# Attention probabilities of heads 0 to 13 turned whole by DMA instead of two thirds by DMA and one third on TensorE

## The chip, the cores and the metric

The program runs on the eight cores of one Trainium2 chip. Every core gets the same instructions and its own data; the cores don't exchange anything. A core has TensorE (PE: matmuls and transposes, with its own weight loads, PEld), VectorE (DVE), ScalarE (ACT), GpSimd (POOL), SyncE (SP, which here only issues DMAs) and 16 DMA engines. The engines run side by side, each through its own list of instructions in order, and meet at semaphores. The metric is the device time in microseconds of the slowest core.

## What is computed

Two batches of 1,024 tokens with 256 features go through a linear attention, a feed-forward layer, a latent attention and a second feed-forward layer, each with a layer norm ahead of it and the residual added. The change lies in the latent attention, which has 16 heads and a causal mask:

```
nkv = rmsnorm(x @ w_ckv);  q, k = from the latents, with a rope part shared by all heads
scores = einsum('bhqd,bhkd->bhqk', q, k) * attn_scale, masked above the diagonal
probs  = softmax(scores, axis=-1)
out    = einsum('bhqk,bhkd->bhqd', probs, v);   y = out @ w_proj
```

A core owns 256 of the 1,024 tokens of its batch as queries and needs all keys that these may see.

## The kernel before

**Tiling.** The 256 queries of a core are two tiles of 128 rows (i = 0 and 1). Tile 1 sees 1,024 keys, tile 0 only 512. The heads are absorbed: a score is a product with the 128 wide latent keys `k_hi`, `k_lo`, and the values are the 64 wide latent `v16`. Every product is made in two or three terms of reduced precision (a high part and the rest), so each operand is split into `_hi` and `_lo`.

**One head.** `query(h)` makes the 256 query columns on PE (5 matmuls); ScalarE copies them (`copy_query`), GpSimd splits them (`split_query`). `scores(h, 1)` is 6 matmuls into a pair of banks, `scores(h, 0)` 3 matmuls into one bank. VectorE takes the minimum (scores are kept negated) with `whole_half` and `masked_half`; ScalarE takes the exponential (`exps`), with the row sum beside it; GpSimd inverts the sum (`invert_sums`).

**Turning the probabilities.** The product with the values needs the probabilities with the keys on the partitions, 12 blocks of 128 x 128 in a head: 8 of tile 1 and 4 of tile 0. Before the change they go two ways.

- Tile 1, heads 0 to 14, by DMA. `probs_rows_hi` (ScalarE, L1544) rounds the 1,024 columns to fp16 rows, `probs_rows_lo` (VectorE, L1387) writes the rest as fp16 rows, and SP issues one DMA transpose for each of the two (L1245) into `p_hi` and `p_lo`. The rows have two buffers, so head h waits for the transposes of head h - 2 (`hi_turned`, `lo_turned`). `p_hi` and `p_lo` have three (`PT = 3`).
- Tile 0 of every head, and tile 1 of head 15, on TensorE. `turn_probs` (L1675) makes 4 fp32 transposes for each group of 4 blocks into a bank; `probs_hi` (ScalarE, L1534) and `probs_lo` (VectorE, L1379) split the bank into fp16.

`values(h, i)` (L1694) makes 3 matmuls for each block, 36 in a head, and `keep_output(h)` (L1394) scales the result into `wide`. The values of a head are made three heads later.

**Order.** All orders are written out by hand. On PE an iteration h is scores(h, 1), values(h - 3), turn_probs(h - 1, 0), scores(h, 0), query(h + 2). On VectorE it is whole_half(h), masked_half(h, 1), probs_rows_lo(h - 1), keep_output(h - 3), masked_half(h, 0), probs_lo(h - 1). On ScalarE it is exps(h, 1), probs_hi(h - 1), copy_query(h + 2), exps(h, 0), probs_rows_hi(h). After iteration 15 PE makes values(13), the turns of head 15, values(14), 14 transposes of the kept outputs, values(15), and then the output projection and the last feed-forward layer. An engine that waits holds up all that stands behind it in its list.

Of the kernel before, what the change touches and what calls it, by code (L numbers as in the profile page):

```python
# [1133 lines left out]
def latent_attention_and_ffn(L):  # L1134
    nc = L.nc
    with ExitStack() as ctx:
# [26 lines left out]
        probs = L.w_proj.rearrange("p h n -> p (h n)")[:, 0:2 * BLOCKS * P].rearrange("p (h n) -> p h n", h=2)  # L1163
# [4 lines left out]
        rows_hi, rows_lo = (L.o[:, n:n + S].bitcast(F16).rearrange("p (h k) -> p h k", h=2)  # L1168
                            for n in (NOWN * H * RKV, NOWN * H * RKV + S))
# [18 lines left out]
        rows_hi_done, rows_lo_done = sem("rows_hi_done"), sem("rows_lo_done")  # L1188
# [19 lines left out]
        s_b = [[L.banks[4].unsqueeze(1)] * 2, [L.pair[0][:, :, :], L.pair[1][:, :, :]]]  # L1208
        q_b = L.banks[5]
        pt_b = [L.banks[0], L.banks[1], L.banks[6]]  # L1210
        o_b = L.banks[7]
# [6 lines left out]
        minus_one, minus_one_set = sb("minus_one", [P, NOWN]), sem("minus_one_set")  # L1218

        LAST = H - 1  # L1220
        on_pe = lambda h: (GROUPS - 1,) if h < LAST else (0, 1, GROUPS - 1)
        counted = lambda h, g: h + 1 + (on_pe(h).index(g) if h == LAST else 0)
        turns = lambda h: 16 * (h // 2 + 1)

# [12 lines left out]
        def _(sp):  # L1237
            for h in range(LAST):
                at = slice(0, TPB)
                if h >= PT:  # L1240
                    sp.wait_ge(pv_done, NOWN * (h - PT + 1))
                for rows, turned, rows_done, signal in ((rows_hi, p_hi, rows_hi_done, hi_turned),
                                                        (rows_lo, p_lo, rows_lo_done, lo_turned)):
                    sp.wait_ge(rows_done, h + 1)
                    sp.dma_start_transpose(turned[:, h % PT, at, :], rows[:, h % 2, :]).then_inc(signal[h % 2], 16)  # L1245
# [72 lines left out]
        def _(dve):  # L1318
# [57 lines left out]
            def probs_lo(h, g):  # L1376
                blocks = slice(g * PER, (g + 1) * PER)
                dve.wait_ge(p_hi_done, counted(h, g))
                nc.vector.tensor_tensor(p_lo[:, h % PT, blocks, :], pt_b[g].rearrange("p (k n) -> p k n", n=P),  # L1379
                                        p_hi[:, h % PT, blocks, :], ALU.subtract).then_inc(p_lo_done, 1)  # L1380

            def probs_rows_lo(h):

                dve.wait_ge(rows_hi_done, h + 1)
                if h >= 2:
                    dve.wait_ge(lo_turned[h % 2], turns(h - 2))
                nc.vector.tensor_tensor(rows_lo[:, h % 2, :], s_b[1][h % 2].rearrange("p a n -> p (a n)"),  # L1387
                                        rows_hi[:, h % 2, :], ALU.subtract
                                        ).then_inc(rows_lo_done, 1)
# [31 lines left out]
            whole_half(0)  # L1421
            latents_lo(TPB - 2)
            latents_lo(TPB - 1)
            masked_half(0, 0)
# [12 lines left out]
            keep_output(H - 3)  # L1437
            for g in on_pe(LAST):
                probs_lo(LAST, g)
            for n in range(NOWN):  # L1440
# [19 lines left out]
        def _(act):  # L1460
# [53 lines left out]
            def exps(h, i):  # L1514
# [3 lines left out]
                if h == 0 and i == 0:  # L1518
                    act.wait_ge(absorbed.c_products, absorbed.NG)
                if h >= 2 and i == 0:  # L1520
                    act.wait_ge(pt_done, h - 1)
                src = s_b[i][h % 2]
                at = slice(first_block[i] * P, (first_block[i] + len(groups_of[i]) * PER) * P)
                dst = src if i == 1 and h < LAST else probs[:, h % 2, at].rearrange("p (a w) -> p a w", w=BANK)
# [4 lines left out]
            def probs_hi(h, g):  # L1529
                blocks = slice(g * PER, (g + 1) * PER)  # L1530
                act.wait_ge(pt_done, counted(h, g))
                if h >= PT:
                    act.wait_ge(pv_done, NOWN * (h - PT + 1))
                nc.scalar.activation(p_hi[:, h % PT, blocks, :], pt_b[g].rearrange("p (k n) -> p k n", n=P), ACT.Copy  # L1534
                                     ).then_inc(p_hi_done, 1)

            def probs_rows_hi(h):

                act.wait_ge(exp_done[1], h + 1)
# [299 lines left out]
```

## Time and profile before

| | us |
|---|---|
| median of 3 runs | 227.72 |
| the 3 runs | 227.27 to 228.36 |
| the profiled execution | 227.97 |
| its span on the slowest core (core 6) | 226.2 |
| PE busy in it | 210.1 (93%) |
| VectorE busy | 156.7 (69%) |
| ScalarE busy | 128.6 (57%) |
| GpSimd busy | 91.9 (41%) |

The span is the time from the first to the last instruction of a core; some 1.8 us of the execution lie outside it. The stage with the change runs from about 130 to 203 us on core 6. Busy shares of the whole span say little about it. Its heads follow each other at an even pace, so it is read by the distance from an instruction to the same instruction of the next head, and by what an engine waits for.

### The profile page before, as it was taken

Reading aid. Unit: us, or ns where it says so; the run is one execution under the profiler, and the core shown is the slowest. Engines: PE = TensorE matmul, PEld = TensorE weight load, DVE = VectorE, ACT = ScalarE, POOL = GpSimd, SP = SyncE. Lnnn points to the kernel's source line nnn. Section 1 sums busy time; section 2 is a strip of 40 time slices with the busy share of each in tenths; the row PEclk is TensorE's granted clock in tenths of the full one; section 3 lists DMA queues with packets and bytes.
Section 4 is the critical chain, followed back from the end, with each engine's and each line's share of the span. In section 5 each row is a group of like instructions: output and inputs, shape, how many; then the busy total and the mean of one; then the engine's idle time right before and its main releaser. Section 6 shows DMA issues by size and latency. Waiting matters only on the chain.

```text
span 226.2 us, 4888 instructions; the slowest of 8 cores (225.0 to 226.2 us)
## 1 busy us (share of the span) xinstructions
PE 210.1 (93%) x1787; PEld 180.8 (80%) x1787; DVE 156.7 (69%) x393; ACT 128.6 (57%) x270; POOL 91.9 (41%) x157
## 2 busy tenths in 40 slices
PE   6769999888999999999999988999999999799994
PEld 6559988686888988887788666888888987699893
DVE  3655321896578365667879679999999999674453
ACT  2532766635534333344375379899899898643351
POOL 4417399443020000900465636775766745102000
PEclk9997999999999999999999999999999999999998
DMA  6979695001993000000000014959969799500001
GB/s 140 271 205 198 122 212 122 2 4 32 313 269 131 0 0 3 0 1 0 4 0 0 3 44 100 135 120 148 91 149 143 83 145 141 116 4 0 3 0 46
DMA packets 54776, 19.80 MB, mean 88 GB/s; under 512 B 44384, under 2 KB 54752, under 8 KB 54752
## 3 DMA queue, kind: packets, MB, share of 16 engines
q1 hardware_dynamic: 54752, 19.49, 44.6%
q8 instruction: 14, 0.23, 0.5%
q14 instruction: 10, 0.08, 0.1%
HBM read 11.36 MB, written 0.26 MB: 51 GB/s over the span
## 4 chain that ended last, share of the span: by engine, by line
DVE 24%; PE 18%; issue 5%; DMA 2%; POOL 1%; ACT 1%; DVEq 0%; POOLq 0%
DVE wide L1387 7%; DVE pair L1371 5%; DVE b_half_min L1362 4%; PE pair L1096 3%; DVE b_p_lo L1379 3%; PE pair L1754 2%; DMA b_p_lo<-wide 2%; PE pair L1611 2%; PE one L759 2%; PE one L1105 2%; PE one L1694 1%; PE pair L772 1%; DVE b_neg_max L1371 1%; DVE wide L1394 1%; PE pair L1600 1%
## 5 line engine op out<-in xcount | busy, mean ns | idle before, releaser
L1660 PE MATMUL pair<-b_kq 128*128 128x512 f32 x144 | 40.3, 405 | 2.2 <-DVE wide L1387 1.8
L1660 PEld LDWEIGHTS pair<-b_kq 128*128 128x128 f32 x144 | 24.7, 189 | 6.7 <-POOL b_kq L1282 1.5
L165 POOL TENSOR_TENSOR ln_var_eps<-ln_mv,eps 128x1 f32<-128x1 f32 (+3 forms) x13 | 2.6, 199 | 57.3 <-DVE ln_mv L158 57.2
L1694 PEld LDWEIGHTS one<-b_v,b_p_hi 128*128 128x128 f16 x384 | 17.4, 98 | 5.3 <-issue 5.3
L1694 PE MATMUL one<-b_v,b_p_hi 128*128 128x64 f16 x384 | 19.1, 193 | 1.4 <-DMA b_p_lo<-wide 1.4
L1525 ACT ACTIVATE pair<-pair,b_neg_max 128x1024 f32<-128x1024 f32 x15 | 16.3, 1088 | 5.8 <-DVE b_neg_max L1371 5.8
L1694 PE MATMUL one<-b_v,b_p_lo 128*128 128x64 f16 x192 | 18.5, 193 | 0.0
L1387 DVE TENSOR_TENSOR wide<-pair,wide 128x1024 f16<-128x1024 f32 x15 | 18.3, 1220 | 0.0
L967 PE MATMUL pair<-f_xt_hi,gu_hi 128*128 128x512 f32 x44 | 17.6, 400 | 0.3 <-ACT f_xt_hi L923 0.3
L930 ACT ACTIVATE f_gate<-pair,gate_s 128x512 f32<-128x512 f32 (+1 forms) x12 | 8.3, 689 | 16.8 <-PE pair L967 16.8
L967 PE MATMUL pair<-f_xt_hi,gu_lo 128*128 128x512 f32 x44 | 17.4, 396 | 0.0
L1694 PEld LDWEIGHTS one<-b_v,b_p_lo 128*128 128x128 f16 x192 | 17.0, 98 | 0.0
L873 DVE SCALAR_TENSOR_TENSOR f_hid<-pair,up_s,f_gate 128x512 f32<-128x512 f32 (+1 forms) x12 | 9.0, 748 | 9.5 <-ACT f_gate L930 9.5
L1544 ACT ACTIVATE wide<-pair 128x1024 f16<-128x1024 f32 x15 | 15.4, 1024 | 0.0
L933 ACT ACTIVATE f_h_hi<-f_hid 128x512 fp32r<-128x512 f32 (+1 forms) x12 | 7.6, 631 | 12.8 <-DVE f_hid L873 12.8
L1371 DVE CUSTOM_DVE_ANT_0 pair<-pair,mask,b_half_min 128x512 f32<-128x512 f32 x16 | 12.1, 759 | 2.7 <-PE pair L1660 0.5
L982 PE MATMUL one<-dn_hi,f_h_hi 128*128 128x256 f32 x48 | 13.5, 287 | 0.1
L967 PE MATMUL pair<-f_xt_lo,gu_hi 128*128 128x512 f32 x44 | 13.5, 395 | 0.0
L1290 POOL TENSOR_TENSOR b_r_sum<-b_row_sum,b_minus_one 128x2 f32<-128x2 f32 x16 | 11.1, 697 | 5.6 <-ACT wide L1525 5.6
L1280 POOL CAST b_kq<-b_q_raw 128x256 fp32r<-128x256 f32 x14 | 5.6, 399 | 19.1 <-ACT b_q_raw L1511 19.1
L982 PE MATMUL one<-dn_lo,f_h_hi 128*128 128x256 f32 x48 | 13.2, 281 | 0.0
L1525 ACT ACTIVATE wide<-pair,b_neg_max 128x512 f32<-128x512 f32 (+1 forms) x17 | 12.1, 711 | 1.0 <-DVE b_neg_max L1371 1.0
(221 smaller groups left out, 625.7 us busy)
## 6 DMA issues: line engine op xcount, KB each, us to landing
wide<-in_w_proj SPq DMA_DIRECT2D x1, 2048.0 KB, 13.7
wide<-in_w_dq_nope_t SPq DMA_DIRECT2D x1, 1536.0 KB, 8.1
x_res<-in_x SPq DMA_DIRECT2D x3, 256.0 KB, 6.6
wide<-in_gate_t SPq DMA_DIRECT2D x2, 320.0 KB, 6.3
wide<-in_up_t SPq DMA_DIRECT2D x2, 320.0 KB, 4.3
wide<-in_down_t SPq DMA_DIRECT2D x1, 640.0 KB, 6.1
w_dk<-in_w_dk_nope_t SPq DMA_DIRECT2D x1, 512.0 KB, 9.6
w_dv<-in_w_dv_t SPq DMA_DIRECT2D x1, 512.0 KB, 11.3
```

The costliest lines, as they stand in the source:

```text
L873: nc.vector.scalar_tensor_tensor(out=hid[rows, t % 2, :], in0=up[rows, :], scalar=L.up_s[rows, t:t + 1], in1=gate[rows, t % 2, :], op0=ALU ...
L930: nc.scalar.activation(gate[to, t % 2, :], g_b[t % 2][rows, :], ACT.Silu, scale=L.gate_s[rows, t:t + 1]).then_inc(gated, 1)
L967: mm = nc.tensor.matmul(dst, wt[:, kk, w], xt[:, kk, chunk(c)], start=(part == 0 and kk == 0 and n == 0), stop=(part == 1 and kk == KD - 1))
L982: mm = nc.tensor.matmul(y_of(i), h[:, t, i * P:(i + 1) * P], w[:, t, :], start=(t == 0 and n == 0 and i % 2 == 0), stop=(t == FT and n == ...
L1290: nc.gpsimd.tensor_tensor(r_sum[:, h % PT, :], row_sum[:, h % PT, :], minus_one[:, :], ALU.pow).then_inc(r_sum_done, 1)
L1362: nc.vector.tensor_reduce(half_min[:, h % 2:h % 2 + 1], s_b[1][h % 2][:, 0, :], AX_X, ALU.min).then_inc(half_min_done, 1)
L1371: nc.vector.tensor_tensor_reduce(out=s, in0=s, in1=L.mask[:, :, :].rearrange("p r n -> p (r n)"), scale=1.0, scalar=half_min[:, h % 2:h % ...
L1387: nc.vector.tensor_tensor(rows_lo[:, h % 2, :], s_b[1][h % 2].rearrange("p a n -> p (a n)"), rows_hi[:, h % 2, :], ALU.subtract).then_inc( ...
L1525: nc.scalar.activation(dst, src, ACT.Exp, scale=-1.0, bias=neg_max[:, h % 2, i:i + 1], accum_out=row_sum[:, h % PT, i:i + 1]).then_inc(exp ...
L1544: nc.scalar.activation(rows_hi[:, h % 2, :], s_b[1][h % 2].rearrange("p a n -> p (a n)"), ACT.Copy).then_inc(rows_hi_done, 1)
L1660: mm = nc.tensor.matmul(s_b[i][h % 2][:, a, :], q[:, h % 2, own], keys[:, a * CH:(a + 1) * CH], start=(n == 0), stop=(n == len(terms) - 1))
L1694: mm = nc.tensor.matmul(dst, pr[:, h % PT, first_block[i] + k, :], v16[:, k, v:v + RKV], start=(k == 0 and n == 0), stop=(k == last and n ...
```

## The change

All 12 blocks of heads 0 to 13 go by DMA: ScalarE and VectorE now write fp16 rows of tile 0 too (`probs_rows_hi(h, 0)`, `probs_rows_lo(h, 0)`), and the two DMA transposes of a head take 12 blocks each. Head 14 (`BY_PE`) stays as it was, 8 blocks by DMA and tile 0 on TensorE; head 15 stays all on TensorE. With that

- `turn_probs`, `probs_hi` and `probs_lo` go for tile 0 of heads 0 to 13;
- the scores of tile 0 get a second bank (bank 6), the exponentials are written in place, and the kept turn of head 14 uses bank 5;
- SP waits for the rows of both tiles before it issues a transpose;
- on PE, values(h - 3) moves from behind scores(h, 1) to behind query(h + 2), and at the end turn_probs(15, 1) is made ahead of values(13);
- on ScalarE, copy_query(h + 2) moves ahead of the rows; on VectorE, keep_output moves to the end of the iteration, and in the first head whole_half(0) moves behind the last two latents_lo.

```
-            for h in range(LAST):
-                at = slice(0, TPB)
+                    sp.wait_ge(rows_done[1], h + 1)
+                    if h < BY_PE:
+                        sp.wait_ge(rows_done[0], h + 1)
+                    n = BLOCKS if h < BY_PE else TPB
+                    sp.dma_start_transpose(turned[:, h % PT, 0:n, :], rows[:, h % 2, 0:n * P]).then_inc(signal[h % 2], 16)
...
+            def probs_rows_lo(h, i):
+                dve.wait_ge(rows_hi_done[i], h + 1)
                 if h >= 2:
                     dve.wait_ge(lo_turned[h % 2], turns(h - 2))
...
                 masked_half(h, 1)
-                probs_rows_lo(h - 1)
+                probs_rows_lo(h - 1, 1)
+                masked_half(h, 0)
+                if h - 1 < BY_PE:
+                    probs_rows_lo(h - 1, 0)
                 if h >= 3:
                     keep_output(h - 3)
-                masked_half(h, 0)
-                probs_lo(h - 1, GROUPS - 1)
...
                     scores(h, 1)
-                    if h >= 3:
-                        values(h - 3, 1)
-                        values(h - 3, 0)
-                    turn_probs(h - 1, 0)
+                    if h > BY_PE:
+                        turn_probs(h - 1, 0)
                     scores(h, 0)
                 if h + 2 < H:
                     query(h + 2)
+                if h >= 3:
+                    values(h - 3, 1)
+                    values(h - 3, 0)
+            turn_probs(LAST, 1)
             values(H - 3, 1)
             values(H - 3, 0)
-            turn_probs(LAST, 1)
             turn_probs(LAST, 0)
             values(H - 2, 1)
```

On SP, the transposes of the first two heads (`wide` holds the rows), before:

```order
L1245 DMA_TRANSPOSE b_p_hi<-wide 128x8x128 [waits b_rows_hi_done]
L1245 DMA_TRANSPOSE b_p_lo<-wide 128x8x128 [waits b_rows_lo_done]
L1245 DMA_TRANSPOSE b_p_hi<-wide 128x8x128 [waits b_rows_hi_done]
L1245 DMA_TRANSPOSE b_p_lo<-wide 128x8x128 [waits b_rows_lo_done]
L1245 DMA_TRANSPOSE b_p_hi<-wide 128x8x128 [waits b_rows_hi_done]
```

and after:

```order
L1253 DMA_TRANSPOSE b_p_hi<-wide 128x12x128 [waits b_rows_hi0_done,b_rows_hi1_done]
L1253 DMA_TRANSPOSE b_p_lo<-wide 128x12x128 [waits b_rows_lo0_done,b_rows_lo1_done]
L1253 DMA_TRANSPOSE b_p_hi<-wide 128x12x128 [waits b_rows_hi0_done,b_rows_hi1_done]
L1253 DMA_TRANSPOSE b_p_lo<-wide 128x12x128 [waits b_rows_lo0_done,b_rows_lo1_done]
L1253 DMA_TRANSPOSE b_p_hi<-wide 128x12x128 [waits b_rows_hi0_done,b_rows_hi1_done]
```

The number of transposes is the same; each holds 12 blocks and waits for the rows of both tiles.

On VectorE, one iteration in the middle of the heads, from the minimum of the whole half to the next one (the two ISA rows are one masked minimum), before:

```order
L1362 TENSOR_REDUCE b_half_min<-pair 128x1
L1371 ISA pair,b_neg_max<-pair,mask,b_half_min 128x512
L1371 ISA b_neg_max 128x1
L1387 TENSOR_TENSOR wide<-pair,wide 128x1024
L1394 TENSOR_TENSOR wide<-one,b_r_sum 128x2x64
L1371 ISA pair,b_neg_max<-pair,mask 128x512
L1371 ISA b_neg_max 128x1
L1379 TENSOR_TENSOR b_p_lo<-one,b_p_hi 128x512
L1362 TENSOR_REDUCE b_half_min<-pair 128x1
```

and after:

```order
L1370 TENSOR_REDUCE b_half_min<-pair 128x1
L1379 ISA pair,b_neg_max<-pair,mask,b_half_min 128x512
L1379 ISA b_neg_max 128x1
L1398 TENSOR_TENSOR wide<-pair,wide 128x1024
L1379 ISA pair,b_neg_max<-pair,mask 128x512
L1379 ISA b_neg_max 128x1
L1398 TENSOR_TENSOR wide<-one,wide 128x512
L1404 TENSOR_TENSOR wide<-one,b_r_sum 128x2x64
L1370 TENSOR_REDUCE b_half_min<-pair 128x1
```

The 512 wide subtraction into `b_p_lo` is replaced by one of the same width into the rows, and the kept output (`b_r_sum`) comes last.

On PE, the end of iteration 14 and the start of iteration 15 after the change (L1709 is values, L1675 scores, L1690 the turn):

```order
L1709 MATMUL one<-b_v,b_p_hi 128x64 x2
L1709 MATMUL one<-b_v,b_p_lo 128x64
L1675 MATMUL pair<-b_kq 128x512 x6
L1690 MATMUL pair<-ident,wide 128x128 x4
L1675 MATMUL one<-b_kq 128x512 x3
L1709 MATMUL one<-b_v,b_p_hi 128x64 x2
```

The turn of head 14 is the only one left among the heads, and the values follow the scores of both tiles.

## Rows read from the trace of the kernel before

**Rows 1.** Timeline of VectorE, heads 2 and 3: start us, duration us, instruction.

```profile
141.36 0.68 DVE L1362 TENSOR_REDUCE b_half_min<-pair 128x1 f32<-128x512 f32 x1
...
145.41 0.68 DVE L1362 TENSOR_REDUCE b_half_min<-pair 128x1 f32<-128x512 f32 x1
```

**Rows 2.** Timeline of VectorE, one later head.

```profile
153.78 0.69 DVE L1362 TENSOR_REDUCE b_half_min<-pair 128x1 f32<-128x512 f32 x1
...
155.29 1.22 DVE L1387 TENSOR_TENSOR wide<-pair,wide 128x1024 f16<-128x1024 f32 x1
...
157.31 0.69 DVE L1379 TENSOR_TENSOR b_p_lo<-one,b_p_hi 128x512 f16<-128x512 f32 x1
157.97 0.69 DVE L1362 TENSOR_REDUCE b_half_min<-pair 128x1 f32<-128x512 f32 x1
```

**Rows 3.** Timeline of PE, one later head, first matmul of each step.

```profile
173.85 1.54 PE L1660 MATMUL pair<-b_kq 128*128 128x512 f32 x6
175.23 0.23 PE L1694 MATMUL one<-b_v,b_p_hi 128*128 128x64 f16 x2
...
176.29 0.64 PE L1675 MATMUL one<-ident,wide 128*128 128x128 f32 x4
176.68 0.94 PE L1660 MATMUL pair<-b_kq 128*128 128x512 f32 x3
...
178.04 1.54 PE L1660 MATMUL pair<-b_kq 128*128 128x512 f32 x6
```

**Rows 4.** Stretches: us, busy PE, PEld, DVE, ACT, POOL; granted clock, DMA share, GB/s.

```profile
160.00:170.00 10.00, 10.00 (x120) 8.69 (x119) 9.71 (x21) 9.00 (x18) 6.48 (x12) 1.00 0.87 133
```

**Rows 5.** Timeline of SP: start us, us that the issue took.

```profile
138.69 1.23 SPq L1245 DMA_TRANSPOSE b_p_hi<-wide  x1
...
159.41 1.23 SPq L1245 DMA_TRANSPOSE b_p_hi<-wide  x1
160.73 1.26 SPq L1245 DMA_TRANSPOSE b_p_lo<-wide  x1
```

**Rows 6.** Stretches around two transposes, columns as in rows 4.

```profile
160.50:161.70 1.20, 1.20 (x9) 1.10 (x8) 1.20 (x5) 1.09 (x4) 0.34 (x1) 1.00 0.97 219
...
162.60:163.95 1.35, 1.35 (x39) 1.30 (x39) 1.21 (x4) 1.02 (x3) 1.35 (x3) 1.00 0.00 0
164.00:167.30 3.30, 3.30 (x34) 2.73 (x32) 3.16 (x7) 3.18 (x7) 1.97 (x4) 1.00 0.89 199
```

**Rows 7.** DMA, 161.7 to 164: queue with packets, MB, share; transfer with us to landing.

```profile
q8 instruction: 1, 0.02, 5.2%
...
b_p_lo<-wide SPq DMA_TRANSPOSE x1, 5.0
```

**Rows 8.** DMA, 164 to 167.4: the next such transfer.

```profile
b_p_lo<-wide SPq DMA_TRANSPOSE x1, 2.8
```

**Rows 9.** DMA queues, 141 to 200: packets, MB, share of 16 engines.

```profile
q1 hardware_dynamic: 28512, 7.08, 87.4%
q8 instruction: 7, 0.11, 1.2%
q14 instruction: 4, 0.03, 0.3%
```

**Rows 10.** Timeline of PE at the end of the heads; in brackets the idle time before.

```profile
193.12 0.94 PE L1660 MATMUL pair<-b_kq 128*128 128x512 f32 x3
195.50 0.22 PE L1694 MATMUL one<-b_v,b_p_hi 128*128 128x64 f16 x2 [1.43 <-DMA b_p_lo<-wide]
...
197.89 0.22 PE L1694 MATMUL one<-b_v,b_p_hi 128*128 128x64 f16 x2
```

**Rows 11.** The chain that ended last, near its end: start us, us.

```profile
190.09 5.28 DMA b_p_lo<-wide
```

**Rows 12.** Timeline of VectorE in the first head.

```profile
126.78 0.68 DVE L1362 TENSOR_REDUCE b_half_min<-pair 128x1 f32<-128x512 f32 x1
127.37 0.54 DVE L1350 TENSOR_TENSOR b_kq<-pair,b_kq 128x128 fp32r<-128x128 f32 x2
```

**Rows 13.** Timeline of PE there.

```profile
127.71 0.96 PE L1660 MATMUL pair<-b_kq 128*128 128x512 f32 x3 [0.43 <-DVE b_kq L1350]
```

More of the change, by code:

```diff
@@ L1187, in latent_attention_and_ffn @@
         pt_done, p_hi_done, p_lo_done = sem("pt_done"), sem("p_hi_done"), sem("p_lo_done")
-        rows_hi_done, rows_lo_done = sem("rows_hi_done"), sem("rows_lo_done")
+        rows_hi_done, rows_lo_done = ([sem(f"rows_{n}{i}_done") for i in range(NOWN)] for n in ("hi", "lo"))
         hi_turned, lo_turned = ([sem(f"{n}{i}_turned") for i in range(2)] for n in ("hi", "lo"))
@@ L1420, in _ @@
                     early_query_lo(0)
-            whole_half(0)
             latents_lo(TPB - 2)
             latents_lo(TPB - 1)
+            whole_half(0)
             masked_half(0, 0)
@@ L1431, in _ @@
                 masked_half(h, 1)
-                probs_rows_lo(h - 1)
+                probs_rows_lo(h - 1, 1)
+                masked_half(h, 0)
+                if h - 1 < BY_PE:
+                    probs_rows_lo(h - 1, 0)
                 if h >= 3:
                     keep_output(h - 3)
-                masked_half(h, 0)
-                probs_lo(h - 1, GROUPS - 1)
-            keep_output(H - 3)
-            for g in on_pe(LAST):
+                if h - 1 == BY_PE:
+                    probs_lo(h - 1, GROUPS - 1)
+            for g in range(GROUPS):
                 probs_lo(LAST, g)
+                if g == 0:
+                    keep_output(H - 3)
             for n in range(NOWN):
@@ L1568, in _ @@
                 for i in (0, 1) if h == 0 else (1, 0):
-                    if h >= 1 and i == 0:
+                    if i == 0 and h > BY_PE:
                         probs_hi(h - 1, GROUPS - 1)
+                    exps(h, i)
+                    if h >= 1 and i == 1 and h < LAST:
                         if h + 2 < H:
                             copy_query(h + 2)
-                    exps(h, i)
+                        probs_rows_hi(h, 1)
                 if h == 0:
                     absorbed.keep_outputs_hi(act, absorbed.NG - 1)
-                if h < LAST:
-                    probs_rows_hi(h)
+                    probs_rows_hi(h, 1)
+                if h < BY_PE:
+                    probs_rows_hi(h, 0)
                 if h == 0:
                     copy_query(2)
-            for g in on_pe(LAST):
+            for g in range(GROUPS):
                 probs_hi(LAST, g)
@@ L1689, in values @@
                 for k in range(last + 1):
[L1690 removed]
+                    if k % PER == 0 and (h == LAST or i == 0 and h >= BY_PE):
                         pe.wait_ge(p_lo_done, counted(h, groups_of[i][k // PER]))
```

73 lines of the change are left out of this document (36 added, 37 removed).

## The prediction, made before the changed kernel ran

> **What bounds the kernel now.** I read the timelines of VectorE and PE over the heads first, then the stretches and the DMA queues, and last the chain of waits at the end of the stage.
>
> The reader should look at the distance between two equal instructions. In the early heads VectorE's minimum comes at 141.36 and 145.41, 4.05 us apart [rows 1]. Later it comes at 153.78 and 157.97, 4.19 us apart [rows 2]. What grew is PE: from head 3 on it makes the values too. Its steps in a later head start at 173.85 (scores of tile 1), 175.23 (values), 176.29 (turn), 176.68 (scores of tile 0 and the query) and again at 178.04 [rows 3]. That is 1.38 + 1.06 + 0.39 + 1.36 = 4.19 us with no gap, and the stretch 160 to 170 shows PE busy for all 10.00 us with the clock granted in full [rows 4]. So PE is the pace, with VectorE 0.14 us a head behind it and ScalarE at 9.00 of 10 us [rows 4].
>
> Then the DMA. A transpose of 8 blocks moves its 0.26 MB in about 1.1 us: the stretch 160.50 to 161.70 holds one, at 219 GB/s over 1.20 us [rows 6]. But from 162.60 to 163.95 the DMA share is 0.00, though a transpose was issued at 160.73 and took until 161.99 to issue [rows 5, 6]. In that stretch one packet of instructions is under way on the eighth queue, and the transpose lands 5.0 us after its issue [rows 7]; the next one of its kind needs 2.8 [rows 8]. So **a fetch of instructions holds up a transpose by 5.0 - 2.8 = 2.2 us**; I take 2.1, since some of it is queueing. Behind it the DMA works off what piled up, from 164.00 to 167.30 at 199 GB/s, 2.5 transposes [rows 6]. At the end of the stage this is on the path: the transpose issued at 190.09 lands 5.28 us later [rows 11], and PE stands for 1.43 us before the values of head 13 [rows 10].
>
> **The change, part by part.**
>
> *PE.* A head loses its 4 transposes: 4.19 - 0.39 = 3.80 us. PE is then no longer the pace.
>
> *VectorE.* The 512 wide subtraction goes from one target to another of the same width and type (0.69 us, [rows 2]), so a head stays at 4.05 us. The changed rows are not in the trace; from both sides: nothing saved, or 0.1 us more or less for a source in SBUF at another place. ScalarE's exchange is alike, one copy of 512 columns for another. At VectorE's pace the stage would gain 0.14 us for each of the 11 heads from 4 to 14: 1.5 us.
>
> *SP.* An issue takes 1.23 to 1.26 us for 8 blocks [rows 5]. For 12 no row exists: between 1.25 (a fixed price) and 1.5 x 1.25 = 1.9. I take 1.9, since the packets come to 1.5 times as many. Two of them are 3.8 us of a head of 4.05: SP keeps up, barely, and each transfer starts up to 0.6 us later.
>
> *DMA.* This is where I see the cost. A transpose of 12 blocks moves 1.5 times the bytes, 1.5 x 1.1 = 1.65 us at the same rate. Per head that is 3.3 us where it was 2.2. The fetches don't go away: from 141 to 200 us there are seven of them on queue 8 and four smaller ones on queue 14 [rows 9]. I charge seven in full, 7 x 2.1 = 14.7 us, and the other four at nothing (at most 0.5 each). Over 14 heads that is 1.05 us a head. So the DMA needs 3.3 + 1.05 = 4.35 us a head against 4.05 of VectorE. **The DMA becomes the bound.** It has slack at first: the values come three heads later, and moving them behind query(h + 2) adds 1.4 us. It runs out, since each stall of 2.1 us takes more than two heads to work off at 0.75 us a head.
>
> *What is queued behind.* A late landing stops PE before values(h - 3), and behind it stand the scores of the next head, for which VectorE waits. It also stops ScalarE and VectorE at the rows of head h + 2, which wait for the same buffer.
>
> *The opening.* whole_half(0) (126.78) no longer stands ahead of the two L1350 at 127.37, for which PE waits 0.43 us [rows 12, 13]. This brings the stage forward by up to 0.6; I take 0.5.
>
> **The sum.** The third transpose (hi of head 1) was issued at 138.69 [rows 5]. Now it waits for the second rows of ScalarE (+0.5), starts after an issue of 1.9, and gains 0.5 at the opening: its transfer starts at 138.7 + 0.5 + 1.9 - 0.5 = 140.6, or a little later, 140.9, since its rows wait for the second exponential. From there 28 transposes are left, 26 of 12 blocks and 2 of 8 (before, 27 of 8 ran from 141 on: 28512 packets [rows 9], 1056 each). 26 x 1.65 = 42.9; 2 x 1.1 = 2.2; stalls 14.7. The end is 140.9 + 42.9 + 2.2 + 14.7 = 200.7, and with 0.2 for the signal 200.9. PE needs this for the values of head 14, which it began at 197.89 [rows 10]. It would now begin at 201.1: **3.2 us later**. All behind it is the same work in the same order. 227.97 (the profiled execution) + 3.2 = 231.2; the median stands 0.25 lower, so 230.9 us, 1.4% slower.
>
> With other prices: issue at 1.25 instead of 1.9 changes nothing, since the DMA is the bound (0.3 us less); stalls at 1.6 instead of 2.1 take off 3.5 us; at 2.4, as the worst landing of 5.28 against 2.8 suggests, they add 2.1.
>
> *A rule against this.* The rate here is 0.26 MB in some 1.1 us, about 240 GB/s [rows 6]. The Trainium skill says otherwise for this case: "TRN2 transpose DMAs are as fast as regular DMAs", with 350 to 400 GB/s expected (Advanced Engine Details and Errata, X-Bar Transpose (TRN2)), while its page DMA: Bandwidth & Descriptors (Latency and other measured facts) has 261 GB/s for a destination that isn't contiguous. By 375 GB/s the 0.39 MB of 12 blocks would take 1.05 us, an estimate from that page, and the DMA would not bind; the row is nearer to the lower figure, so I go by the row.
>
> **The rivals.**
>
> *A. Faster: the DMA hides it.* The pace is VectorE's. It needs stalls of about 1.5 us or less in the loaded queue, or fewer fetches (PE has 56 transposes and their weight loads less to fetch), or a higher rate for the longer transfer. For it: the transfers of before were rarely back to back, and the stretch at 0 GB/s is only 1.35 us of the 2.1 [rows 6]. At 1.35 a stall the DMA would end at 140.9 + 45.1 + 9.5 + 0.2 = 195.7, before PE asks. Gain: 1.5 for the pace and 0.5 for the opening; of the 1.43 us before the values of head 13 nothing, as the turn of head 15 takes its place. 227.7 - 2.0 = 225.7 us. Against it: the landing of 5.0 us.
>
> *B. Even.* Stalls of 1.6 to 1.8 us: the end of the DMA at 197 to 198.6, near the 197.89 of before. 226.6 to 228.9, 227.7 us.
>
> *C. Much slower.* The stops on PE grow so long that its clock falls from 2.4 to 1.2 GHz in places, or SP stands on a full queue. Some 10 us of PE work at half speed would add 5 us or so: 235 us. Against it: the stretches show the clock at 1.00 even where PE waits (1.43 us before the values of head 13).
>
> That the change doesn't do what it says, I rule out: the orders show 12 blocks in each transpose and no turn of tile 0 in heads 0 to 13.
>
> **How the numbers follow.** The forecast (229 to 233 us) has 0.55, A 0.20, B 0.20, C 0.05. About 0.5%, 1.14 us, is what a measurement of this kernel tells from no change. Faster by more than that: 0.20. Within: 0.20. Slower: 0.60. The range leaves out C and the better half of A: 225.9 to 233.0.
>
> **What would show it.** Right: the landing of a transpose grows from 3 us to over 5 in the later heads; PE waits before L1709 for DMA in several heads, 1 to 2 us each; VectorE's distance is 4.05 in heads 3 to 6 and larger later; the queue's stretches show hardly any idle time except at fetches; the values of head 14 begin near 201. Wrong: PE idles a little in every head for VectorE and no landing is waited for (A), or an issue on SP of well over 1.9 us, which would make SP the bound at over 4.05 us a head. The weakest step is the price of a fetch, which I have from landings in a queue that was not full.

## The result, and the profile of the changed kernel

The changed kernel takes 228.34 us (median of 20 runs; 19 lie between 227.03 and 230.10, and one, in a slower state of the chip that is left out of all ratios, is at 247.48), the kernel before 227.38 us in the same session (20 runs). The ratio is 1.0043, with a 95% interval of 1.0025 to 1.0061. That is 1.0 us slower: within the 0.5% that I had set as the bound of no change, but on the slower side of it. I had forecast 230.9 us. The changed kernel ran again on two other chips, at 1.0042 (1.0015 to 1.0069) and 1.0026 (1.0001 to 1.0051).

The profiled execution took 229.72 us. Span and clock of each core:

```profile
core 0: 227.3 us, clock 0.968
core 1: 228.0 us, clock 0.967
core 2: 223.2 us, clock 0.992
core 3: 223.0 us, clock 1.000
core 4: 224.9 us, clock 0.985
core 5: 224.0 us, clock 0.992
core 6: 224.6 us, clock 0.983
core 7: 223.6 us, clock 1.000
```

Before, the eight cores lay between 225.0 and 226.2 us. Now six of them are faster than any core before, and the two that decide are slower. So there are two stories: what the change gains on a core, and what makes some cores lose it.

**The heads.** The timeline of VectorE on core 1, one later head:

```profile
156.59 0.68 DVE L1370 TENSOR_REDUCE b_half_min<-pair 128x1 f32<-128x512 f32 x1
...
158.09 1.22 DVE L1398 TENSOR_TENSOR wide<-pair,wide 128x1024 f16<-128x1024 f32 x1
...
160.63 0.68 DVE L1370 TENSOR_REDUCE b_half_min<-pair 128x1 f32<-128x512 f32 x1
```

A head takes 4.04 us where it took 4.19 [rows 2]; the row in the middle has no bracket, so VectorE doesn't wait for the DMA that reads its buffer. On five of the eight cores neither VectorE nor ScalarE waits for a transpose anywhere in the heads, on the others (0, 2 and 5) once or twice, for 0.2 to 0.6 us. The same stretch of core 1 as in rows 4, with the same columns:

```profile
160.00:170.00 10.00, 9.85 (x111) 8.53 (x110) 9.56 (x20) 9.38 (x18) 7.56 (x14) 1.00 1.12 201
```

The DMA share went from 0.87 to 1.12 and the rate from 133 to 201 GB/s [rows 4]. It carries half as much again and hardly holds the heads up. It is close to doing so: between 145 and 190 us the DMA queue is without a packet for 1.4 to 3.1 us on the eight cores, where it was for 8.5 to 11.7 us before. The issues on SP (start, us that the issue took):

```profile
164.67 1.43 SPq L1253 DMA_TRANSPOSE b_p_lo<-wide  x1
166.21 1.82 SPq L1253 DMA_TRANSPOSE b_p_hi<-wide  x1
...
174.27 2.45 SPq L1253 DMA_TRANSPOSE b_p_hi<-wide  x1
...
191.76 1.27 SPq L1253 DMA_TRANSPOSE b_p_lo<-wide  x1
```

An issue of 12 blocks takes 1.4 us as a rule, and more where a fetch of instructions falls into it (2.45 us) or has just ended (1.82 us).

**The end of the heads.** The timeline of PE on core 1 and, behind the dots, on core 3 (start, us, in brackets the idle time before):

```profile
196.50 0.22 PE L1709 MATMUL one<-b_v,b_p_hi 128*128 128x64 f16 x2 [2.00 <-DMA b_p_lo<-wide]
198.34 2.52 PE L1780 MATMUL pair<-ident,wide 128*128 128x128 f32 x14
...
194.47 0.22 PE L1709 MATMUL one<-b_v,b_p_hi 128*128 128x64 f16 x2 [2.12 <-DMA b_p_lo<-wide]
195.52 1.73 PE L1780 MATMUL pair<-ident,wide 128*128 128x128 f32 x14
```

The first row of each is the values of head 14. Before, they began at 197.89 with no wait, and the wait of 1.43 us stood one head earlier [rows 10]. Now PE stands for about 2 us for the last transpose. What that transpose did, in the DMA queues of core 1 from 192.9 to 195.7 (GB/s in 40 slices; queue, packets, MB, share; us from issue to landing):

```profile
GB/s 7 88 161 227 278 293 274 293 278 293 293 293 282 516 198 106 33 7 0 0 0 0 0 0 0 0 0 0 0 0 4 7 7 7 11 11 7 7 0 0
q1 hardware_dynamic: 1056, 0.26, 42.4%
q8 instruction: 1, 0.02, 2.7%
b_p_lo<-wide SPq DMA_TRANSPOSE x1, 4.6
```

and of the kernel before, core 6, from 195.8 to 197.2:

```profile
q1 hardware_dynamic: 1070, 0.26, 83.7%
b_p_lo<-wide SPq DMA_TRANSPOSE x1, 2.9
```

The reader should see the fetch on queue 8 and the row of zeros behind it. All but a few of the 1056 packets pass at 293 GB/s within some 1.1 us, then nothing for 0.8 us while the fetch is under way, and the stragglers come last. From issue to landing it is 4.6 us instead of 2.9. In this kernel a fetch falls on the last transpose on all eight cores.

**The clock.** Stretches of core 1 just behind this wait, columns as in rows 4, and one of core 3:

```profile
197.00:198.00 1.00, 1.00 (x23) 1.00 (x21) 0.00 (x0) 0.00 (x0) 0.00 (x0) 0.50 0.00 0
...
199.00:200.00 1.00, 1.00 (x7) 1.00 (x6) 0.00 (x0) 0.00 (x0) 0.00 (x0) 0.50 0.00 0
...
198.50:199.50 1.00, 1.00 (x11) 1.00 (x11) 1.00 (x3) 0.00 (x0) 0.00 (x0) 1.00 0.06 16
```

Core 1 was granted half of the clock (1.2 of 2.4 GHz) for some 3 us; core 3, after a wait as long, was not. The 14 transposes of L1780 take 2.52 us on core 1 and 1.73 on core 3. Core 4 fell in the same way. From the start of the values of head 14 to the end it is 223.0 - 194.5 = 28.5 us on core 3, as before (226.2 - 197.9 = 28.3), 224.9 - 195.2 = 29.7 on core 4 and 228.0 - 196.5 = 31.5 on core 1. Core 1, like core 0, also ran at 0.81 of the clock from 207 us on, here core 0:

```profile
212.00:218.00 6.00, 6.00 (x48) 6.00 (x47) 2.83 (x7) 3.16 (x7) 0.00 (x0) 0.81 0.01 3
```

This has its own share in the profiled time. Core 0 was not granted half of the clock anywhere between 130 us and its end, and yet it needs 227.3 - 197.4 = 29.9 us from the values of head 14 on, 1.4 us more than core 3. No other profile has 0.81 at this place. Those of asis, fill, swap and open (below) have it for some 15 us between 25 and 48 us, long ahead of the heads, on two or four cores of the second die. Nothing here shows what brings it on, and nothing ties it to the change.

### The profile page after: what moved, and what is told of

It is laid out like the page before. It is cut to its first block, busy times and chain, and to the rows that moved or that the text cites. A ratio compares the mean times of both kernels' runs of the same rounds, so it can differ in the third digit from the quotient of the medians.

```text
span 228.0 us, 4776 instructions; the slowest of 8 cores (223.0 to 228.0 us)
## 1 busy us (share of the span) xinstructions
PE 209.2 (92%) x1731; PEld 181.5 (80%) x1731; DVE 156.8 (69%) x393; ACT 129.1 (57%) x270; POOL 91.9 (40%) x157
## 4 chain that ended last, share of the span: by engine, by line
PE 22%; DVE 20%; issue 6%; DMA 2%; ACT 1%; DVEq 0%; SPq 0%; ACTq 0%
DVE wide L1398 8%; PE pair L1096 4%; DVE b_half_min L1370 4%; DVE pair L1379 3%; PE pair L1770 3%; PE pair L1626 2%; DMA b_p_lo<-wide 2%; DVE one L1379 2%; PE one L1105 2%; PE one L759 2%; PE one L1709 2%; PE pair L772 1%; DVE b_neg_max L1379 1%; PE one L59 1%; PE pair L1675 1%
## 5 line engine op out<-in xcount | busy, mean ns | idle before, releaser
L1675 PE MATMUL pair<-b_kq 128*128 128x512 f32 x120 | 31.9, 403 | 3.2 <-DVE wide L1398 2.4
L1675 PEld LDWEIGHTS pair<-b_kq 128*128 128x128 f32 x120 | 21.1, 188 | 8.4 <-issue 3.6
L1537 ACT ACTIVATE pair<-pair,b_neg_max 128x1024 f32<-128x1024 f32 (+1 forms) x22 | 21.0, 955 | 3.9 <-DVE b_neg_max L1379 3.8
L1398 DVE TENSOR_TENSOR wide<-pair,wide 128x1024 f16<-128x1024 f32 (+1 forms) x22 | 23.1, 1050 | 0.0
L1709 PE MATMUL one<-b_v,b_p_hi 128*128 128x64 f16 x384 | 19.9, 196 | 2.0 <-DMA b_p_lo<-wide 2.0
L1709 PEld LDWEIGHTS one<-b_v,b_p_hi 128*128 128x128 f16 x384 | 18.2, 100 | 3.3 <-issue 2.8
L1555 ACT ACTIVATE wide<-pair 128x1024 f16<-128x1024 f32 (+1 forms) x22 | 19.4, 887 | 0.2
L1709 PE MATMUL one<-b_v,b_p_lo 128*128 128x64 f16 x192 | 19.3, 196 | 0.0
L1709 PEld LDWEIGHTS one<-b_v,b_p_lo 128*128 128x128 f16 x192 | 17.5, 100 | 0.0
L982 PE MATMUL one<-dn_lo,f_h_hi 128*128 128x256 f32 x48 | 13.2, 281 | 0.0
L174 DVE TENSOR_SCALAR ln_xn<-x_res,ln_mv,ln_rstd 128x256 f32<-128x256 f32 x24 | 11.3, 513 | 2.1 <-POOL ln_rstd L167 2.1
L880 DVE TENSOR_TENSOR f_h_lo<-f_hid,f_h_hi 128x512 fp32r<-128x512 f32 x10 | 8.2, 818 | 6.3 <-ACT f_h_hi L933 6.3
## 6 DMA issues: line engine op xcount, KB each, us to landing
wide<-in_w_proj SPq DMA_DIRECT2D x1, 2048.0 KB, 13.2
```

The costliest lines, as they stand in the source:

```text
L174: L.nc.vector.tensor_scalar(L.xn[:, s, :], L.tile(t), L.mv[:, s, 0:1], L.rstd[:, s:s + 1], ALU.subtract, ALU.mult).then_inc(norm.out, 1)
L982: mm = nc.tensor.matmul(y_of(i), h[:, t, i * P:(i + 1) * P], w[:, t, :], start=(t == 0 and n == 0 and i % 2 == 0), stop=(t == FT and n == ...
L1398: nc.vector.tensor_tensor(rows_lo[:, h % 2, at], s_b[i][h % 2].rearrange("p a n -> p (a n)"), rows_hi[:, h % 2, at], ALU.subtract).then_in ...
L1537: nc.scalar.activation(dst, src, ACT.Exp, scale=-1.0, bias=neg_max[:, h % 2, i:i + 1], accum_out=row_sum[:, h % PT, i:i + 1]).then_inc(exp ...
L1555: nc.scalar.activation(rows_hi[:, h % 2, columns(i)], s_b[i][h % 2].rearrange("p a n -> p (a n)"), ACT.Copy).then_inc(rows_hi_done[i], 1)
L1675: mm = nc.tensor.matmul(s_b[i][h % 2][:, a, :], q[:, h % 2, own], keys[:, a * CH:(a + 1) * CH], start=(n == 0), stop=(n == len(terms) - 1))
```

## The experiments

"Behind X" means that the edit is made to kernel X. Where the numbers below count cores, they come from the stretches of all eight cores of a profiled execution. The theory: the pace is gained, and it is lost behind the last transpose, first as a longer wait of PE, then as half clock behind the wait. The rival is that of my prediction: the DMA binds.

### Does filling the wait bring the gain back? (asis, fill, swap, open)

*asis* is the changed kernel unchanged.

> The changed kernel as it is, once more, beside its variants. What the profile of it showed: VectorE keeps its 4.05 us a head, cores left alone span 223 to 224 us (before: 225 to 226), but PE waits 1.8 to 2.1 us for the last DMA transpose, and after it two of eight cores run at half clock for 3 us. Theory 1 (clock): the slowest core is one whose clock fell; so the spans of the cores should lie from 222 to 228, the short ones with a clock of 0.99 or more. Theory 2 (landing alone): all cores end within 1.5 us of each other. Both: 228.3 us, within 1.

1.0042 (1.0015 to 1.0069). Core 0 fell to 0.50 behind a wait of 2.73 us. Core 5 fell elsewhere, at 136 us, and that was new to me. Its stretches, and the same scores of head 2 on PE there and on core 6, which did not fall:

```profile
135.00:136.00 1.00, 0.42 (x2) 0.41 (x3) 1.00 (x4) 1.00 (x4) 0.92 (x3) 0.97 1.27 290
136.00:137.00 1.00, 1.00 (x4) 0.81 (x3) 0.72 (x4) 1.00 (x2) 0.92 (x3) 0.50 0.26 55
...
135.58 3.87 PE L1675 MATMUL pair<-b_kq 128*128 128x512 f32 x9 [0.84 <-DVE wide L1398]
...
134.37 2.32 PE L1675 MATMUL pair<-b_kq 128*128 128x512 f32 x9 [0.84 <-DVE wide L1398]
```

This fall costs 3.87 - 2.32 = 1.55 us.

*fill*, behind the changed kernel:

```diff
             turn_probs(LAST, 0)
+            keep_busy(L, L.banks[3], 16)
             values(H - 2, 1)
```

> The changed kernel with 16 idle transposes on PE (1.8 us at full clock) between the turn of head 15 and the values of head 14, where PE else waits for the DMA. They are no work of the reference. Theory 1 (the clock falls because PE stands still for 1.8 to 2.1 us): the stretches at 0.50 go, the wait is the same length, 0.8 to 1.5 us faster than the changed kernel, 227 us. Theory 2 (the landing alone costs): the same time as the changed kernel, 228.3. Theory 3 (the lower clock late in the program is a matter of load): the stretch at 0.81 from 207 us on stays or is longer.

0.9992 (0.9971 to 1.0014), against 1.0042 of the same kernel without the 16 idle transposes. They compute nothing and add work to PE. The wait they leave (core 1):

```profile
194.40 0.22 PE L1709 MATMUL one<-b_v,b_p_hi 128*128 128x64 f16 x2 [0.34 <-DMA b_p_lo<-wide]
```

The values of head 14 start no earlier than in the changed kernel (7.6 us behind VectorE's reduction of head 15 on average of the cores, in both), and no core falls behind them. From these values to the end it is 28.1 to 28.5 us on all eight cores. So what fill gains, 0.5%, is the clock.

*swap*, behind the changed kernel: work that has to be done anyway takes the place of the filler.

```diff
-            values(H - 2, 1)
-            values(H - 2, 0)
...
             pe.wait_ge(o_kept, H - HEADS_OF_BLOCK)
             pe.wait_ge(q_copied, H - EARLY)
+            pe.wait_ge(p_lo_done, counted(BY_PE, GROUPS - 1))
             for t in range(NOWN):
...
                 mm.then_inc(ot_done, 1)
+            values(H - 2, 1)
+            values(H - 2, 0)
```

> The changed kernel with the 14 transposes of the kept outputs (1.56 us) ahead of the values of head 14, in the place of most of the wait. Theory 1: no core falls to half clock, and 1.3 to 1.6 us of the wait are used: spans of 221.5 to 224.5, 225.5 to 226.5 us in all, faster than both kernels. Theory 2 (only the wait counts): 1.5 us faster than the changed kernel, 226.8. If the DMA landing weren't what PE waits for, no change: 228.3.

0.9970 (0.9946 to 0.9994): faster than both kernels. The 1.7 us of transposes stand where PE stood.

*open*, behind the kernel **before**: only the first reduction goes behind the last two latents.

```diff
-            whole_half(0)
             latents_lo(TPB - 2)
             latents_lo(TPB - 1)
+            whole_half(0)
             masked_half(0, 0)
```

> The kernel before with one part of the change alone: in the first head the minimum of the whole half goes behind the last two latents_lo on VectorE. By my sum it brings the heads forward by 0.5 us: 226.9 to 227.1 where the kernel before has 227.4. Rival: what VectorE gives PE early, it takes back at the masked minima of head 0, 0.0.

0.9972 (0.9952 to 0.9993). This one line, without the rest, gives the kernel before as much as all of swap does (0.9970 on the same chip), and swap contains it.

### Where does the DMA bind, and does its load make the last wait? (warm, dma8, dup, late)

*warm*, behind swap: fillers at the two waits of PE near 133 us as well.

```diff
                     scores(h, 0)
+                if h == 1:
+                    pe.wait_ge(absorbed.c_lo_done, absorbed.NG)
+                    keep_busy(L, o_b, 8)
                 if h + 2 < H:
                     query(h + 2)
+                if h == 1:
+                    keep_busy(L, o_b, 6)
```

> The swapped order, and beside it 8 transposes of the identity ahead of the query of head 3 and 6 behind it, where TensorE waits 1.02 and 0.83 us around 132 to 134 us (swap, core 3). In the asis, fill and swap runs 7 of 24 cores show the granted clock at 0.50 for some 3 us just behind these two waits. Clock theory: the fills take the idle time and that fall goes on all eight cores, so that the slowest core loses no 1.5 us there: 0.4 to 0.8% under before, up to 0.4% under the swapped order (ratio 0.997 there). Rival (the clock follows load and power, not the idle stretch): the falls stay on some cores, ratio as in the swapped order, 0.997.

0.9974 (0.9948 to 1.0000): nothing gained over swap, which ran on another chip. The falls at 133 to 139 us are gone on all eight cores, as the clock theory had it; elsewhere one core in four had them, so eight cores without one could still be chance. But on cores 3 to 7 VectorE and ScalarE now wait for the DMA four to six times, up to 1.75 us. There the DMA queue is without a packet for only 0.3 to 0.9 us between 145 and 190 us, and a head takes 4.15 to 4.2 us instead of the 4.04 of cores 0 to 2. Several fetches took over 2 us there, where most cores of the changed kernel have 0.9 to 1.8. So with 24 blocks a head the DMA is near its limit, and on these cores at it. That the added instructions moved the fetches to worse places is likely, but not shown. I had not expected this.

*dma8*, behind the changed kernel. The four blocks of tile 0 are turned for the first three heads alone, so this part of the computation is left out:

```diff
-                    n = BLOCKS if h < BY_PE else TPB
+                    n = BLOCKS if h < PT else TPB
```

> From head 3 on the DMA turns 8 blocks instead of 12; the four blocks of tile 0 are left as they were, so this part of the computation is left out. Everything else waits as in the changed kernel. If the DMA load of 12 blocks costs nothing on the way (VectorE sets 4.05 us per head) and only delays the values of head 14: the heads keep 4.05, TensorE's wait ahead of the values of head 14 falls from 2.0 to 1.0 to 1.5 us, the total is 0.5 to 1.0 us under the changed kernel. If the DMA set the pace in the changed kernel, as I predicted (4.35 per head), heads would go from there to 4.05 and the total would fall by 3 us.

1.0011 (0.9986 to 1.0037), and the wait (core 3):

```profile
196.17 0.22 PE L1709 MATMUL one<-b_v,b_p_hi 128*128 128x64 f16 x2 [2.02 <-DMA b_p_lo<-wide]
```

The wait missed what I expected: with a third less to transpose (the queue is empty for 8 to 14 of its 57 us) it is still 1.7 to 2.3 us on all cores, so the load of the queue does not make it. Here too a fetch falls on the last transpose of every core, and four cores fall to half clock behind it. The heads keep 4.05 us (141.18 to 189.78 for 12 on core 5), and the ratio is 0.15 to 0.3% under that of the changed kernel, with intervals that overlap. The rival's 3 us are not there.

*dup*, behind the changed kernel: each head turns 8 blocks a second time into a buffer that nobody reads.

```diff
+                    if turned is p_hi and h < BY_PE:
+                        sp.wait_ge(again_done, 16 * h)
+                        sp.dma_start_transpose(again[:, :, :], rows[:, h % 2, 0:TPB * P]).then_inc(again_done, 16)
...
                     act.wait_ge(hi_turned[h % 2], turns(h - 2))
+                    act.wait_ge(again_done, 16 * min(h - 1, BY_PE))
```

> A third transpose of 8 blocks per head, into a buffer nobody reads: 32 blocks per head instead of 24. By the price I predicted (0.135 us per block, stalls of 2.1 us, 14.7 us in a stage) a head would take the DMA 4.4 + 1.05 = 5.4 us and the stage would be some 14 us longer. By what the trace of the changed kernel shows (12 blocks in 1.40 us in a loaded queue, stalls 10.5 us in all, 0.75 a head) it is 3.73 + 0.8 = 4.5 us, the stage 0.45 x 13 = 6 us longer. If SyncE's issue is the bound (1.4 + 1.4 + 1.25 = 4.05 us and the stalls with it) 8 us longer.

243.92 us, 1.0692 (1.0646 to 1.0738). VectorE and SP of core 5:

```profile
169.31 0.68 DVE L1374 TENSOR_REDUCE b_half_min<-pair 128x1 f32<-128x512 f32 x1
172.90 1.22 DVE L1402 TENSOR_TENSOR wide<-pair,wide 128x1024 f16<-128x1024 f32 x1 [1.94 <-DMA b_p_lo<-wide]
175.44 0.68 DVE L1374 TENSOR_REDUCE b_half_min<-pair 128x1 f32<-128x512 f32 x1
...
157.62 3.41 SPq L1254 DMA_TRANSPOSE b_p_hi<-wide  x1
161.07 1.28 SPq L1257 DMA_TRANSPOSE b_again<-wide  x1
162.45 1.43 SPq L1254 DMA_TRANSPOSE b_p_lo<-wide  x1
164.42 2.79 SPq L1254 DMA_TRANSPOSE b_p_hi<-wide  x1
167.27 1.26 SPq L1257 DMA_TRANSPOSE b_again<-wide  x1
```

A head takes 4.7 us (core 2: 56.9 us for 12 heads) to 5.2 us (core 5: 62.6). SP issues with hardly a gap, and the DMA queue is without a packet for 0.7 to 1.4 us of the 50 between 145 and 195 us: both are full, and this run does not part the one from the other. I had expected 4.5 us by the changed kernel's trace and 5.4 by the price of my prediction; it lies between. Take off the third issue, 1.3 us, and by this estimate 24 blocks need 3.5 to 3.9 us a head. That is under VectorE's 4.05, but not by much. The mechanism of my forecast, a full queue that sets the pace, exists one step of load further on. The total of 16 us holds more than the queue: cores fell to half clock in the middle of the heads too, behind their waits.

*late*, behind the changed kernel: the edit of open, backwards.

> The changed kernel with the first reduction of the masked heads back ahead of the last two latents, as before the change. The move alone, made in the kernel before, brought 0.28% (0.07 to 0.48). If its gain adds up: 0.6 us slower than the changed kernel, ratio 1.007. If the earlier opening only makes TensorE wait at 132 to 134 us and lets its clock fall on some cores: no slower, and no core with a clock under 1.00 between 130 and 140 us.

1.0112 (1.0082 to 1.0143), 0.7 to 0.9% above the three ratios of the changed kernel, that is 1.6 to 2.0 us. The opening alone does not account for that. VectorE's first and last row of the opening, the first `latents_lo` and the reduction of head 1, on core 3 of late and, behind the dots, of the changed kernel:

```profile
119.14 0.29 DVE L1358 TENSOR_TENSOR b_kq<-pair,b_kq 128x128 fp32r<-128x128 f32 x1
132.92 0.68 DVE L1370 TENSOR_REDUCE b_half_min<-pair 128x1 f32<-128x512 f32 x1
...
117.41 0.29 DVE L1358 TENSOR_TENSOR b_kq<-pair,b_kq 128x128 fp32r<-128x128 f32 x1
130.58 0.68 DVE L1370 TENSOR_REDUCE b_half_min<-pair 128x1 f32<-128x512 f32 x1
```

That is 13.78 us against 13.17, and it is 13.8 on all cores of late and of the kernel before, 13.2 on all cores of the changed kernel and of open. So the move is worth 0.6 us in either kernel. The first rows of the two already stand 1.7 us apart, and ahead of them the kernels don't differ. Late ran on another chip than the three runs of the changed kernel, and where its remaining 1.0 to 1.4 us come from stays open. That the earlier opening only made the clock fall is wrong: three cores of late fell between 130 and 140 us.

### Can the fetch be moved off the last transpose? (shift, swapshift, asis2)

If a fetch comes after a fixed number of instructions of PE (they follow each other every 8 to 11 us in the heads), then fewer instructions ahead of it put it later.

```diff
+def keep_busy_wide(L, bank, matmuls):
+    four_times = L.ident[:, :].unsqueeze(1).to_broadcast([P, 4, P])
+    for n in range(matmuls):
+        L.nc.tensor.matmul(bank[:, 0:4 * P].rearrange("p (a n) -> p a n", n=P), L.ident[:, :], four_times, start=True, stop=True)
...
-            keep_busy(L, kv_b[0], WARM_UP)
+            keep_busy_wide(L, kv_b[0], 2)
...
-            keep_busy(L, L.banks[3], 8)
+            keep_busy_wide(L, L.banks[3], 1)
```

*shift* is this behind the changed kernel, *swapshift* behind swap, *asis2* the changed kernel on their chip.

> The changed kernel with the two fillers of TensorE that stand ahead of the heads (16 and 8 transposes of 128 columns) written as 2 and 1 matmuls of 512 columns: 36 instructions fewer on TensorE, about the same busy time. In the traces of the changed kernel an instruction fetch (queue q8) begins 0.3 to 1.0 us, 14 to 24 of TensorE's records, ahead of the point where TensorE stops for the last transposed rows of head 14, and the last transpose then takes 2.0 to 3.3 us instead of the 0.95 to 1.2 us it takes in the kernel before, where the fetch lies 3 to 4 us ahead of it. Fetch theory: 36 instructions fewer put that fetch behind the stop; the wait on the last transpose falls from 1.7 to 2.7 us to 0.5 to 1.2 us, no core falls to half clock there, and the time is 1 to 2 us under the changed kernel, at 0.993 to 0.998 of before. Rival (the last transpose is slow because two heads' 12 block transposes are still queued ahead of it, or for another reason): wait and time as in the changed kernel, 1.004.

1.0075 (1.0045 to 1.0105), a miss: slower than the changed kernel (1.0026 on this chip, below). The fetch moved only from 0.3 to 0.8 us ahead of PE's stop to 0 to 0.5 us ahead of it, and still fell on the last transpose of all eight cores. The wait grew to between 2.2 and 3.1 us, and five cores fell. Core 2, the slowest:

```profile
198.02 0.22 PE L1716 MATMUL one<-b_v,b_p_hi 128*128 128x64 f16 x2 [3.06 <-DMA b_p_lo<-wide]
...
200.00:201.00 1.00, 1.00 (x6) 1.00 (x5) 0.04 (x1) 0.00 (x0) 0.00 (x0) 0.50 0.00 0
```

> The same 36 instructions taken from the swapped order (14 transposes of kept outputs ahead of the values of head 14). There the last transpose is held up as well (2.1 to 2.9 us) and only the 14 transposes cover it, which end 0.0 to 0.3 us ahead of the landing. Fetch theory: the rows of head 14 land 1 us earlier, but the 14 transposes (1.7 us) now reach past that, so this order gains little over shift: 0.991 to 0.997 of before. If the fetch can't be moved: 0.997 as in the swapped order.

0.9953 (0.9929 to 0.9976). Here the fetch came, on two of eight cores, just as the last transpose ended, and did not hold it up. Core 2, 192.9 to 194.2:

```profile
GB/s 0 0 16 79 55 150 244 252 268 307 291 276 315 268 291 291 299 276 284 307 291 276 315 284 284 284 299 276 284 307 284 237 214 103 32 528 8 0 0 0
q1 hardware_dynamic: 1056, 0.26, 89.4%
q8 instruction: 1, 0.02, 4.7%
b_p_lo<-wide SPq DMA_TRANSPOSE x1, 2.8
```

and core 5 of the same execution, 192.8 to 195.9:

```profile
q1 hardware_dynamic: 1055, 0.26, 37.5%
q8 instruction: 1, 0.02, 3.8%
b_p_lo<-wide SPq DMA_TRANSPOSE x1, 5.3
```

2.8 us from issue to landing where the transpose got away, 5.3 where some of its packets were caught, in one execution of one program. On the other core that got away it was 2.8 us too, on the six that didn't 4.4 to 5.3. What decides so close a race, the rows don't tell. No kernel put the fetch clearly behind the transpose, so the gain of that alone stays unmeasured.

> The changed kernel again on the chip of the two others: 1.004 of before, waits of 1.7 to 2.7 us on the last transpose, half clock behind it on one or two of eight cores.

1.0026 (1.0001 to 1.0051), with four cores at half clock behind waits of 1.99 to 2.75 us.

### Do the 12 blocks gain anything at all? (tail, swapshift2)

*tail*, behind open, that is, behind the kernel before with 8 blocks by DMA and the turn on TensorE in every head:

```diff
+            turn_probs(LAST, 1)
             values(H - 3, 1)
             values(H - 3, 0)
-            turn_probs(LAST, 1)
             turn_probs(LAST, 0)
```

> The kernel before (8 blocks by DMA, tile 0 turned by TensorE in every head) with two of the change's orders alone: the first reduction of the masked heads behind the last two latents, and the turn of head 15's tile 1 ahead of the values of head 13, where TensorE stands 0.9 to 1.8 us for the DMA. The opening alone gave 0.9972. If the values of head 14 then start 0.9 us earlier: 0.993 to 0.995. If the last transpose, which lands about when those values start today, is the next to be waited for: 0.995 to 0.9975. If the three moves of the change were worth as much without the 12 blocks as with them, this is as fast as the swapped order with 36 instructions less, 0.9953.

0.9954 (0.9932 to 0.9976). PE and DMA (195.3 to 196.9) of core 7 at the last transpose:

```profile
197.28 0.22 PE L1694 MATMUL one<-b_v,b_p_hi 128*128 128x64 f16 x2 [0.49 <-DMA b_p_lo<-wide]
...
b_p_lo<-wide SPq DMA_TRANSPOSE x1, 2.9
```

No core has a fetch in the last transpose and none falls. The wait ahead of the values of head 13 is covered by the 8 transposes, and what is left stands ahead of head 14.

> The swapped order with 36 instructions less again, on the chip of tail: 0.9953 of before, 0.993 to 0.998. The pace of 4.05 instead of 4.14 to 4.19 us a head should put the last reduction of VectorE (head 15) 1.0 to 1.6 us ahead of tail's, measured from that of head 1. If the 12 blocks are worth anything, it is faster than tail by this, less what the last transpose loses to the fetch.

1.0014 (0.9983 to 1.0045), where the same kernel had 0.9953 on another chip. VectorE's stretch from head 1 to head 15 was 56.2 to 57.7 us, ahead of tail's 58.1 to 58.6, as expected. But on five cores the last issue then came 4.1 to 4.6 us behind that reduction (192.63 to 193.22 us) instead of the usual 2.8, held up by an earlier fetch near 187.5, and the last transpose was held up on top. The 12 blocks gain 0.4 to 2.4 us in the heads and give them back in the last two. What gains is the two orders. They need no 12 blocks, and tail, with two moved calls, is the version that I would keep.

## Why the prediction was wrong

**"PE is the pace, with VectorE 0.14 us behind it": right.** A head went from 4.19 to 4.04 us. From the reduction of head 1 to that of head 15 it was 191.46 - 133.34 = 58.1 us before (core 6) and is 186.80 - 130.58 = 56.2 on core 3, a gain of 1.9 where the sum has 1.5. Over all cores it was 58.1 to 58.3 and is 56.2 to 57.0, 1.7 on average.

**"SP. I take 1.9": mis-sized.** 1.4 us for 12 blocks, near the lower of my bounds (1.25). It did not decide by itself.

**"I charge seven in full, 7 x 2.1 = 14.7 us": this is the step that failed.** Two things are wrong with it. The seven fetches are those from 141 to 200 us. On core 6 the last of them comes at 199.1 us, behind the last landing at 197.5, so it holds up no transpose; six are to be charged, before and after. And in the changed kernel these six cost less. From the first to the last packet of each, its transposes take 10.3 to 12.4 us more in all than the 1.62 us that 12 blocks need alone, 1.7 to 2.1 us a fetch. The kernel before loses 13.9 to 17.1 us by the same account, so there 14.7 was right in all, and it did not hold in a fuller queue. Why a fetch costs less there, no run tells.

**"26 x 1.65 = 42.9": mis-sized by a little.** Most transposes of 12 blocks take 1.6 us, and four to seven on each core 1.4. Together with the stalls the queue of the changed kernel works 52.6 to 55.0 us from the third transpose to the last packet, against 59.8 in my sum (42.9 + 2.2 + 14.7), and it is without a packet for another 1.9 to 3.2 us. Before, it was for 10 to 13.

**"140.9": too late.** On core 1, which opens near the time that I took, the third transpose starts at 139.5 us. Of these 1.4 us, 0.5 is the issue, which I took at 1.9.

**"The DMA becomes the bound": wrong, narrowly.** The last packet came at 195.6 us on core 1, not at 200.7: 1.4 us for the earlier start, 3.7 for the shorter work with its empty stretches counted in. That the queue still ran empty shows that it was not the bound. dup shows it full one step further on, and warm and swapshift2 show the limit touched on single cores.

At 1.62 us for 12 blocks the rate is 0.39 MB / 1.62 us = 243 GB/s, and at 1.4 us, the best of the trace, 281 GB/s. The Trainium skill's page DMA: Bandwidth & Descriptors, section Latency and other measured facts, has 261 GB/s for a transpose whose middle dimension is not contiguous, which lies between the two. The 350 to 400 GB/s of the Trainium skill's page Advanced Engine Details and Errata, section X-Bar Transpose (TRN2), no transpose here reaches.

**The opening, 0.5 us: right.** Late and the changed kernel differ by 0.6 us there on every core, and open gained 0.28%, 0.6 us, in the kernel before.

**Rival A, the DMA hides it, 225.7 us:** its mechanism is what the heads show, and its gain of 2 us is there (0.6 at the opening, 1.7 in the heads). But it has the last transpose land before PE asks for it, and there it failed. From the reduction of head 15 to the values of head 14 it was 197.89 - 191.46 = 6.4 us before, bounded by PE. It is 194.47 - 186.80 = 7.7 us now, bounded by a transpose with a fetch in it. Over all cores it was 6.1 to 6.7 and is 7.3 to 7.9, so every core gives back about 1.2 us.

**Rival C, the clock, at 5%:** "against it: the stretches show the clock at 1.00 even where PE waits". I had one wait of 1.43 us to go by, and the change made it 2.0. Counted over the profiles (190 to 210 us): behind a last wait of 1.7 us or more that nothing fills, 17 of 48 cores fall to half clock (after, asis, asis2, shift, late, dma8). With a filler or the swap it is 1 of 40, and in the three kernels of 8 blocks with TensorE's turn none of 24. The second place, near 133 us, adds four falls on the 24 cores of the changed kernel's three profiles. At some 1.5 us a fall, and with the slowest of eight cores being the time, a third of the cores is enough. In the runs beside asis2 the median core averages 224.6 us, as it does in the kernel before, while the slowest averages 226.3 against 225.8.

So the forecast failed, and the time came out in the case of no change, near rival B, by luck and not for B's reason: what B has the DMA take in the heads was lost behind them.

## What to carry to other kernels

When an engine gets faster, look at what its last instruction in the stage waits for: here the time saved on PE turned into a longer wait at the end, and a wait that long costs more than itself, since the clock of some cores falls behind it and the slowest core is the time. Cover such a wait with work that is due anyway before taking work off the engine. Try the order alone, without the change that it was made for: here two moved calls gave 0.5%, and the large change on top of them nothing that lasted from one chip to the other.

## What I had not expected of the hardware

- A fetch of instructions and a DMA transpose hold each other up. The last transpose lands 4.3 to 5.4 us after its issue with a fetch in it and 2.7 to 3.1 without; the fetch itself takes 0.9 to 1.4 us behind the last transpose and up to 2.3 among them, in the kernels before and after. Where it falls is a property of the program: on the last transpose in all 8 cores of the changed kernel in each of its three profiles, in none of the 24 cores of before, open and tail, where TensorE turns tile 0 of every head. The Trainium skill (Runtime: NRT & Kernel Launch, Instruction fetch mechanics) calls the cost of such a fetch "mostly hidden". For PE the traces agree: in the stretch 160 to 170 us it is busy for all 10.00 us on core 6 before [rows 4], with a fetch at 162.0. For a transpose beside it they do not: 2.8 against 5.3 us to landing.
- The clock can fall to half after a wait of 1.9 us, and after two waits of 0.99 and 0.83 us within 2.7 us (near 133 us: 20 of 80 cores in the ten profiles of the changed arrangement without a filler there, dup aside, and none of 24 in the kernels with TensorE's turn, which have one wait of 1.32 us there). The same wait on another core leaves it full.
- One kernel came out at 0.9953 and at 1.0014 on two chips with intervals that don't overlap. Within half a per cent, compare kernels on one chip.
